# Term stores on other DMA queues, own tiles and maxima parts moved between engines, end reordered

**Trace summary.** One profiled execution on the slowest core, in us unless ns is written; L12 is line 12 of the kernel. 1 busy time (PEld: TensorE's weight loads), 2 busy tenths in 40 slices (PEclk: granted clock), 3 DMA queues, 4 the chain that ended last, 5 costly groups with the idle time before them and its releaser, 6 DMA issues.

```text
span 540.5 us, 8465 instructions
## 1 busy us (share of the span) xinstructions
PE 412.1 (76%) x2558; PEld 222.8 (41%) x2560; DVE 293.1 (54%) x690; ACT 240.0 (44%) x502; POOL 271.7 (50%) x247
## 2 busy tenths in 40 slices
PE   4999229628888888888888776479899988998800
PEld 1773004213333333333333465236555655655500
DVE  3747517617777777777761275913333332333345
ACT  1267216516666666666677333023333233333211
POOL 5578953056666666666512300055656666666332
PEclk9599659959999999999999785589999999999965
DMA  7536433464454444544534710022222222222074
GB/s 229 207 64 205 165 107 97 169 192 135 145 143 143 144 142 144 144 144 145 154 116 120 171 52 27 0 69 70 71 61 76 69 72 78 62 84 59 2 255 133
DMA packets 37807, 63.00 MB, mean 117 GB/s; under 512 B 7281, under 2 KB 20007, under 8 KB 37774
## 3 DMA queue, kind: packets, MB, share of 16 engines
q1 hardware_dynamic: 27358, 38.22, 22.6%
q0 software_dynamic: 9872, 23.84, 15.5%
q10 hardware_dynamic: 544, 0.53, 0.3%
HBM read 46.44 MB, written 18.01 MB: 119 GB/s over the span
## 4 chain that ended last, share of the span: by engine, by line
PE 50%; DVE 12%; DMA 11%; issue 11%; SPq 9%; ACT 5%; another core or an unknown queue 1%; POOL 0%; DVEq 0%; POOLq 0%; ACTq 0%
PE ps L1511 11%; PE ps L1374 9%; PE ps L1392 8%; PE ps L1521 6%; SPq L477 5%; DMA k_rows<-w_gu 4%; PE ps L1359 4%; ACT probs L660 3%; PE ps L1502 2%; PE ps L1378 2%; DVE x_sb L1206 2%; DMA x_sb<-in_x 2%; PE ps L1495 2%; DMA hT<-inv_rows 1%
## 5 line engine op out<-in xcount | busy, mean ns | idle before, releaser
L1016 DVE CUSTOM_DVE_ANT_0 junk<-ps,bias_t 128x1024 bf16<-128x1024 f32 x128 | 155.4, 1219 | 51.8 <-PE ps L1359 51.7
L660 ACT ACTIVATE probs<-ps 128x512 f32<-128x512 f32 x256 | 140.7, 601 | 94.7 <-DVE ps L1027 66.7
L1374 PE MATMUL ps<-q_st,k_st 122*128 122x512 bf16 x256 | 83.5, 394 | 30.8 <-DMA q_st<-m_row 27.9
L1392 PE MATMUL ps<-probs,v_st 128*32 128x256 f32 x1024 | 69.1, 387 | 19.3 <-issue 18.6
L1511 PE MATMUL ps<-w_gu,probs 128*128 x188 | 81.9, 559 | 0.0
L894 POOL DMA_INDIRECT probs<-xn_rows,bias_t x47 | 48.0, 1022 | 65.4 <-DVE bias_t L1177 50.5
L901 POOL DMA_INDIRECT z_rows<-probs,bias_t x47 | 48.0, 1021 | 51.4 <-DVE probs L1198 35.3
L759 POOL TENSOR_SCALAR bias_t<-dist,slopes 128x1920 f32<-128x1920 f32 x13 | 66.7, 5130 | 6.5 <-DVE mx L1016 6.1
L1191 DVE TENSOR_TENSOR probs<-probs,ps 128x224 f32<-128x224 f32 x47 | 18.2, 388 | 87.1 <-ACT probs L727 56.4
L1374 PEld LDWEIGHTS ps<-q_st,k_st 122*128 122x128 bf16 x256 | 21.3, 98 | 87.7 <-issue 59.8
L1521 PE MATMUL ps<-w_dn,probs 112*128 x188 | 48.4, 380 | 0.4 <-ACT probs L722 0.4
(11 more groups left out here) (196 smaller groups left out, 497.2 us busy)
## 6 DMA issues: line engine op xcount, KB each, us to landing
k_st<-k_rows SPq DMA_DIRECT2D x32, 192.0 KB, 3.1
qx<-q_rows SPq DMA_DIRECT2D x32, 128.0 KB, 2.7
w_gu<-in_gate_proj POOLq DMA_DIRECT2D x16, 224.0 KB, 4.1
w_gu<-in_up_proj POOLq DMA_DIRECT2D x16, 224.0 KB, 4.4
w_dn<-in_down_proj POOLq DMA_DIRECT2D x16, 224.0 KB, 5.0
q_st<-q_rows SPq DMA_DIRECT2D x16, 192.0 KB, 2.6
kx<-k_rows SPq DMA_DIRECT2D x32, 64.0 KB, 2.5
os_rows<-o_sb SPq DMA_DIRECT2D x14, 128.0 KB
```

What stands on the lines that cost most here:

```text
L660: act.activation(probs[:, j % 4, CH * ch:CH * ch + CH], ps_st[(NU * c + u) % 3], ACT.Exp).then_inc(exp_done, 1)
L1016: dve.tensor_tensor_reduce(junk[:, n % 2, :], ps_max[n % 2].rearrange("p b n -> p (b n)"), bias_t[:, g % 2, off:off + T], 1.0, -3.0e38, AL ...
L1374: last = pe.matmul(ps_st[n % 3], k_st[0:R_ALL, ch, s, j * P:j * P + P], q_st[0:R_ALL, s, CH * ch:CH * ch + CH], start=True, stop=not own)
L1392: last = pe.matmul(ps_o[32 * g:32 * g + 32], v_st[:, c % 2, j, :], probs[:, j % 4, QG * g:QG * g + QG], start=(j == 0), stop=(j == NT - 1))
```

**Starting point.**

| What | us |
|---|---|
| median of three runs (546.06 to 548.35) | 547.09 |
| the profiled execution's own time | 542.28 |
| span of its trace | 540.5 |
| TensorE busy, matmuls | 412.1 (76%) |
| VectorE / ScalarE / GpSimd busy | 293.1 / 240.0 / 271.7 |
| heads in the steady loop, 190.0 to 256.5: TensorE / VectorE / ScalarE / GpSimd busy of 66.5 | 59.16 / 52.42 / 45.28 / 40.52 |
| from 104.0 to 117.5: TensorE / VectorE / ScalarE busy of 13.5 | 0.53 / 1.32 / 0.63 |
| last head, 293 to 306: TensorE / VectorE / ScalarE busy of 13.0 | 8.93 / 2.84 / 8.54 |

**Task.**

```python
h = _layernorm(x) * (1 + ca) + sa
q = (einsum('bte,fe->btf', h, Wq) + bq) * d ** -0.5      # 16 heads of d = 16
k = einsum('bte,fe->btf', h, Wk) + bk
scores = einsum('bihd,bjhd->bhij', q, k) - slopes[:, None, None] * abs(pos_i - pos_j)
probs = softmax(scores)
out = einsum('bhij,bjhd->bihd', probs, v)
x = x + ga * (out @ Wo.T + bo)                           # then the experts, on a second layer norm
```

**Change tried.** Terms 0 to 3 of heads 2 to 7 are stored by ScalarE, two after each of its four evacuations of values. SyncE keeps terms 4 and 5 of those heads, now after the first maxima rows and the loads of head 2. All terms of heads 8 to 15 are stored by GpSimd, four in each of the steps 0, 1 and 2. ScalarE copies the transposed maxima to SBUF and GpSimd makes both bf16 rows; VectorE made the second row before. VectorE adds the bias of six own tiles of each head, not four. Expert loads start at step 7, not 1, so that seven experts are issued after the join of the heads. At the end the sums are inverted a step earlier, the first 14 heads are normalised inside the last step, and the projection of their part comes ahead of the last merge.

```diff
+C_EXP = 7
-OWN_DVE = (0, 2, 4, 6)
+OWN_DVE = (0, 1, 2, 3, 4, 6)
...
+        def store_term(eng, w, f, first, last, g):
+            rows, part = ((q_rows, Q_PARTS[g]), (k_rows, K_PARTS[g]))[w]
+            return eng.dma_start(rows[first:last, D * g:D * g + D, :],
+                                 qk_part[D * first - P * f:D * last - P * f, w, f, part, :])
... SyncE, before the loop
             load_st(0)
-            load_st(1)
-            store_terms(1, 0, 2, HT, range(6))
             sp.wait_ge(al_stored, 16)
             load_al(0)
+            load_st(1)
             load_al(1)
-            sp.wait_ge(qk_stored[1], 16 * 12)
... SyncE, step(c)
+                if c == H - 2:
+                    store_o(c - 1)
                 if 2 <= c + 1 < H:
+                    if c == 1:
+                        sp.wait_ge(qk_stored[1], 16 * 4)
+                    if c + 1 == HT:
+                        sp.wait_ge(qk_stored[2], 16 * 12)
...
                 if 2 <= c + 3 < H:
+                    if c == -1:
+                        sp.wait_ge(qk_terms, 16 * 8)
...
-                if c == 0:
-                    sp.wait_ge(qk_split, 8)
-                    store_terms(2, 1, HT, H, range(6))
-                    sp.wait_ge(qk_stored[2], 16 * 12)
+                if c == -1:
+                    sp.wait_ge(qk_split, 4)
+                    store_terms(1, 2, HT, (4, 5))
... ScalarE, after each evacuation of values
+                act.wait_ge(qk_second, 4)
+                for w in range(2):
+                    store_term(act, w, 0, 2, HT, g).then_inc(qk_terms, 16)
...
+            def part_rows(g):
+                act.wait_ge(mT_ready, g + 1)
+                if g >= 1:
+                    act.wait_ge(m_done, g)
+                act.copy(m_f[:], ps_m).then_inc(m_copied, 1)
+            part_rows(0)
... GpSimd
+            def split_rows(g):
+                pool.wait_ge(m_copied, g + 1)
+                if g >= 1:
+                    pool.wait_ge(m_in, 16 * R_M * g)
+                link(pool.tensor_copy(m_row[:, 0, :], m_f[:]))
+                pool.tensor_tensor(m_row[:, 1, :], m_f[:], m_row[:, 0, :], ALU.subtract).then_inc(m_done, 1)
... GpSimd, step(c)
+                if 1 <= c + 1 < H:
+                    split_rows(c + 1)
+                if 0 <= c and c + 3 < H:
+                    make_bias_p(c + 3)
+                if 0 <= c < 3:
+                    pool.wait_ge(qk_split, 8)
+                    for w in range(2):
+                        for g in (2 * c, 2 * c + 1):
+                            store_term(pool, w, 1, HT, H, g).then_inc(qk_stored[2], 16)
...
-                if c >= 1:
-                    load_expert(c - 1)
                 if c == H - 2:
                     join_heads()
+                for n in range(first_expert(c), first_expert(c + 1)):
+                    load_expert(n)
+            def first_expert(c):
+                return max(0, min(c, H - 3) - C_EXP) + max(0, c - H + 3) * 3
... VectorE, step(c)
                         own_tile(c, 2 * p)
+                        if 2 * p + 1 in OWN_DVE:
+                            own_tile(c, 2 * p + 1)
...
-                    if p == 1 and 0 <= c + 1 < H:
-                        rest_rows(c + 1)
-                    if c == H - 1 and p == 1:
+                    if c == H - 2 and p == 3:
                         invert_sums()
+                    if c == H - 1 and p == 2:
+                        normalise_last(H - 2)
                     if c == H - 1 and p == 3:
-                        normalise_last(H - 2)
+                        dve.wait_ge(att_in, 16 * 4)
+                        normalise(slice(0, P), 0)
+                        normalise(slice(0, P - 2 * D), 1)
... TensorE, end
             sum_pv(H - 1, 3)
-            merge_o(H - 1)
             pe.wait_ge(wo_done, 1)
             pe.wait_ge(att_done, 1)
             for t in range(3):
                 project_o(t, 0)
+            merge_o(H - 1)
```

More of the change, by code:

```diff
@@ L201, in adaln_block @@
         mx = sb("mx", [P, 2, NT])
+        m_f = sb("m_f", [NT, P])
         m_row = sb("m_row", [NT, R_M, P], BF16)
@@ L305, in adaln_block @@
         qk_stored = [sem(f"qk_stored{n}") for n in range(3)]
+        qk_terms = sem("qk_terms")
         mx_in = [sem(f"mx_in{s}") for s in range(2)]
@@ L319, in adaln_block @@
         mT_ready = sem("mT_ready")
-        m_part = sem("m_part")
+        m_copied = sem("m_copied")
         m_done = sem("m_done")
@@ L471, in store_head, with store_terms @@
                                  src).then_inc(qk_head[h], 16)
-            def store_terms(n, f, first, last, terms):
-                for w, (rows, parts) in enumerate(((q_rows, Q_PARTS), (k_rows, K_PARTS))):
+            def store_terms(n, first, last, terms):
+                for w in range(2):
                     for g in terms:
-                        sp.dma_start(rows[first:last, D * g:D * g + D, :],
-                                     qk_part[D * first - P * f:D * last - P * f, w, f, parts[g], :]).then_inc(qk_stored[n], 16)
+                        store_term(sp, w, 0, first, last, g).then_inc(qk_stored[n], 16)
             def load_max(g):
@@ L508, in _ @@
             sp.wait_ge(qk_split, 4)
-            store_terms(0, 0, 0, 2, (4, 5))
+            store_terms(0, 0, 2, (4, 5))
             sp.wait_ge(al_done, 1)
@@ L539, in step @@
                     load_al(c + 1)
-                if 0 <= c - 1 < H_LOOP:
+                if 0 <= c - 1 < H_LOOP - 1:
                     store_o(c - 1)
@@ L544, in step @@
                 if 2 <= c + 3 < H:
+                    if c == -1:
+                        sp.wait_ge(qk_terms, 16 * 8)
+                    if c + 3 == HT:
+                        sp.wait_ge(qk_stored[2], 16 * 12)
                     sp.wait_ge(max_used, NT * c + 2 * NT)
                     load_max(c + 3)
-                if c == 0:
-                    sp.wait_ge(qk_split, 8)
-                    store_terms(2, 1, HT, H, range(6))
-                    sp.wait_ge(qk_stored[2], 16 * 12)
+                if c == -1:
+                    sp.wait_ge(qk_split, 4)
+                    store_terms(1, 2, HT, (4, 5))
             steps(step)
@@ L646, in _ @@
                 evac_qk(n, Q1 + n - 4, (n - 4) // 2, 1, n % 2)
-                if n > 4:
+                if 4 < n < 7:
                     second_part(n - 1, (n - 5) // 2, 1, (n - 1) % 2)
+            def part_rows(g):
[4 more added lines that the diff above has]
+            part_rows(0)
+            second_part(6, 1, 1, 0)
             second_part(7, 1, 1, 1)
@@ L663, in step @@
                         evac_o(c - 1)
-                    if u == 3 and 0 <= c + 1 < H:
+                    if u == 3 and 1 <= c + 1 < H:
                         part_rows(c + 1)
@@ L673, in evac_o @@
                 act.copy(o_sb[:, h % 2, :], ps_o).then_inc(o_evac, 1)
[L675 to L680, removed]
             steps(step)
@@ L821, in _ @@
                     third_part(n - 1, (n - 5) // 2, 1, (n - 1) % 2)
+            def split_rows(g):
[4 more added lines that the diff above has]
+                pool.tensor_tensor(m_row[:, 1, :], m_f[:], m_row[:, 0, :], ALU.subtract).then_inc(m_done, 1)
+            split_rows(0)
             third_part(7, 1, 1, 1)
@@ L825, in _, with gate_signs, gate_sizes, gate_output @@
             pool.tensor_scalar(modc[:, 3, :], modc[:, 3, :], 1.0, None, ALU.add).then_inc(raw_mod, 1)
[L826 to L837, removed]
+            def gate_signs():
+                pool.wait_ge(act_evac, count(GATE, "act"))
+                link(pool.tensor_scalar(gsign[:], gates[:], 0.0, 2.0, ALU.is_ge, ALU.mult))
+                link(pool.tensor_scalar(gsign[:], gsign[:], -1.0, None, ALU.add))
+            def gate_sizes():
+                link(pool.tensor_tensor(gabs[:], gates[:], gsign[:], ALU.mult))
+                link(pool.tensor_scalar(gabs[:], gabs[:], GATE_MIN, None, ALU.max))
+            def gate_output():
+                link(pool.tensor_tensor(gates[:], gabs[:], gsign[:], ALU.mult))
+                pool.wait_ge(act_evac, count(WO, "act"))
+                pool.tensor_tensor(wo_sb[:], wT[:, 3], gates[:, 0:1, :].broadcast_to([P, KE, E]), ALU.mult).then_inc(wo_done, 1)
+            def add_o_bias():
+                link(pool.tensor_tensor(o_bias[:], o_bias[:], gates[:, 0, :], ALU.mult))
+                pool.wait_ge(xh_done, NT)
+                pool.tensor_tensor(x_sb[:], x_sb[:], o_bias[:].unsqueeze(1).broadcast_to([P, NT, E]), ALU.add).then_inc(xg_done, 1)
             def load_expert(n):
@@ L866, in step @@
                     make_bias_d(c + 3)
-                if c == 1:
+                if 1 <= c + 1 < H:
[4 more added lines that the diff above has]
+                    pool.wait_ge(qk_split, 8)
+                    for w in range(2):
+                        for g in (2 * c, 2 * c + 1):
+                            store_term(pool, w, 1, HT, H, g).then_inc(qk_stored[2], 16)
+                if c == 3:
```

(29 more changed lines are left out.)

**Estimate beforehand.** The prediction took SyncE's order, with term stores ahead of maxima rows, to bound the kernel at the start. Its terms, 22 (start) + 4 (loop) + 6 (end) = 32 us, led from 547 to 515 us, range 502 to 531.

**Outcome.** The edit saved 7.4% of the run time.

The kernel took 503.62 us (median of ten runs, 499.45 to 508.19) against 546.57 us (539.08 to 550.48). The ratio is 0.9256, with a 95% interval of 0.9193 to 0.9319, which is 40.7 of 546.57 us. Ratios and intervals in this document compare fast runs alone, so they differ a little from the quotients of the medians. The span of the profiled execution fell from 540.5 to 502.9 us, by 37.6.

The account below looks back on a forecast made before the run.

Parts of the forecast that it names:

- its term of 4: In the loop: maxima come 0.3 us a head earlier than before, 4 us over the 14 heads with maxima.
- its 6: At the end: the 8.04 us in which the inverted sums come back move under the last head; 6 us should show.
- The start: Up to the first heads: term stores leave SyncE's order, shortening two TensorE waits for maxima rows, 22 us on the path.
- the first wait: TensorE's 14.9 us wait ahead of head 0's first transposed scores: 9 us of it should go.
- ScalarE's issues and the crowded transfers: At the start: eight ScalarE stores, some 9 us, ahead of needed biases and parts, while all heads' bias rows are stored.
- The second wait: TensorE's wait ahead of head 2's first transposed scores: it should go whole, 13 us.
- a small subtraction taken from VectorE: In the loop: VectorE loses one small subtraction while gaining two additions of 0.294 us; no size of its own given.
- The row that the prediction rested on: Loop profile: VectorE stands idle 2.8 us a head before its maxima, 14.1 us over five heads.
- The strongest other side: Start stays where it was, two additions stretch 16 heads by 0.59 us each: 556 us; slower by over 0.5% given 0.04.

**Why the prediction was right in its total and wrong in two terms.**

**The main cause.** The kernel went from 546.57 to 503.62 us by two separate things. With the term stores moved off SyncE, and the later expert loads and gate work that go with it, it took 0.9715 of the time before (0.9663 to 0.9766), and the trace had head 3 19.45 us earlier. With the maxima rows alone changed it took 0.9746 (0.968 to 0.9812), and a head 11.86 us, not 13.31. Up to the transpose for head 15 the traces of these two save 18.35 and 16.76 us, together 35.1 of the 37.7 of the whole change there. By the ratios the two leave some 2% of the time over (0.9715 x 0.9746 is 0.947, against 0.9256). By the spans of the single traces they leave nothing: 23.1 and 19.3 us are more than the 37.6 of the whole. What lies behind head 15 took 254 to 259 us in the traces of these two kernels, before and after, with no order that fits the changes, and this rest was not settled.

The forecast was 515 us, in a range of 502 to 531. That 503.62 us lies in it is in part luck: the loop gained over 13 us more than its term of 4, and the end none of its 6.

**The start: right, though not in each part.** The prediction read two waits for maxima rows, of 14.9 and 13.0 us, as the price of SyncE's order, in which 24 term stores at about 1.2 us each stood ahead of small transfers that everything waits for. It took 22 us for them, and 20.15 came. The trace before bears the reading out: head 0's rows were finished at 56.81 us and SyncE placed them at 74.37, right behind the landing of its stores. For the first wait the prediction gave back 6 us for ScalarE's issues and the crowded transfers; 4.8 us of the wait were left, and the first transposed scores came 8.2 us earlier where 9 were forecast. Of the two reasons the trace shows the second: the chain runs through the store of the bias rows, which took 12.70 us and not 9.1, while the rows, finished at 61.49 us, waited for SyncE until 65.84. The second wait went, but a load for head 4 then took 8.24 us on the path while GpSimd's stores ran.

**The loop: right in direction, the wrong term and size.** The prediction took 0.77 us a head off TensorE for two additions, put some of it back for VectorE, and counted 0.3 us a head, 4 us in all. The two tiles are worth 0.13 us a head (11.86 against 11.73), which the total does not show: the full change with four own tiles took 502.74 us and with six 503.62. In the kernel before, six tiles alone made it slower, by 1.05% (0.31% to 1.79%).

What it missed is a line that it named only as a small subtraction taken from VectorE. The first value sums of a head waited for the finished maxima rows, and VectorE made the second row only between two maxima, so TensorE stood 1.38 us in each head. The change lets TensorE go as soon as ScalarE has copied the maxima out. Three more kernels tie the length of a head to this wait:

| Kernel | wait, us | head, us | head less wait |
|---|---|---|---|
| before | 1.38 | 13.31 | 11.93 |
| maxima rows alone changed | none | 11.86 | 11.86 |
| the same, GpSimd's rows later and waited for | 1.61 | 13.55 | 11.94 |
| six own tiles alone | 1.79 | 13.50 | 11.71 |

In the third VectorE has no row to make, and the gain is still gone: it was TensorE's wait and not VectorE's work. The last line shows what two tiles on VectorE do where the wait stands. They take work from TensorE, so that a head less its wait is as short as in the full change (11.73 us), but they make the wait 0.41 us longer, and a head 0.19 us.

The row that the prediction rested on could have told it. VectorE's idle time before its maxima, 14.1 us over five heads, was read as room in which further additions would be partly free. Near half of it was the echo of the stall, as TensorE delivers no scores while it stands: with the maxima rows alone changed it is 7.8 us, and after the whole change 5.2.

Why the sums have to wait at all lies in the program: the sums and the transposed maxima share a PSUM bank. The Trainium skill, page "PSUM — Partial Sum Buffer", section "PSUM bank collisions raise a hardware error", says that two engines must not access one bank of the same partitions in the same cycle. No run here shows such a collision; the traces show only what the wait costs.

**The end: wrong.** The prediction moved the 8.04 us in which the inverted sums come back under the last head, for 6 us. Measured from the last value sums of head 13 to the first projection, the end took 26.53 us before and 26.74 after. The first fault is that most of the 8.04 us already lay under the last head. The timeline of TensorE before:

```profile
301.24 1.07 PE L1392 MATMUL ps<-probs,v_st 128*32 128x256 f32 x16 [0.69 <-ACT probs L660]
...
306.14 2.90 PE L1417 MATMUL ps<-wo_sb,attT 128*128 128x256 f32 x6 [2.68 <-DVE attT L1050]
```

From the end of its last value sums to the projection there were 3.83 us, 2.68 of them idle for the normalised heads, so no more than 3.83 us could show. After, these are 4.49 us, all idle:

```profile
268.43 2.90 PE L1475 MATMUL ps<-wo_sb,attT 128*128 128x256 f32 x6 [4.49 <-DVE attT L1111]
```

The second fault is in the transfers. The chain of the kernel before has these lines:

```profile
293.90 1.90 DMA inv_rows<-sum_c
...
296.70 8.04 DMA hT<-inv_rows
```

The inverse was ready for its store 4.3 us earlier against head 13. But the store then took 4.95 us and not 1.90, behind 0.9 MB of loads just issued on the same queue, and the loads of the inverse 9.48 us and not 8.04. With the store issued ahead of those loads it took 1.92 us, yet the loads of the inverse took 11.57, and only 0.9 us came of it. Why the loads of the inverse took 9.48 us in the full change was not settled. So two steps failed: that the 8.04 us lay open on the path, and that a transfer issued earlier takes as long as it did.

**The strongest other side**, for 556 us, had the crowded start keep its place and both additions stretch each head. The start fell by 20 us; the additions do lengthen a head where the wait stands, by 0.19 us and not 0.59.

**What to carry to other kernels.**

Where a profile gives idle time of the bounding engine as "issue", with no releaser, look up which semaphores the program waits for there and which engine ended something within 0.1 to 0.2 us of the start: here such a wait, in each pass, was worth 1.45 us, and the work moved between engines 0.13. Let the reader of a shared bank copy it out and go, and do the arithmetic from the copy on an engine that has time. Small transfers that release the next stage should not stand behind bulk stores in one issuer's order, but a transfer issued earlier meets other traffic, so its old duration is not its new one.

**What the hardware showed that was not expected.**

A VectorE subtraction of 8 x 128 elements took 0.27 us with one operand in PSUM, though GpSimd's multiplication of 128 x 1920 elements had started 0.22 us ahead of it. With both operands in SBUF it took 3.23 to 3.59 us in the eleven heads in which that multiplication started 0.17 to 0.53 us ahead of it, and 0.27 to 0.28 us in the two in which GpSimd did nothing; the kernel was 4% slower. The Trainium skill, page "SBUF — State Buffer", section "Who interferes with whom", says that a tensor_tensor with both inputs in SBUF contends with GpSimd's reads, and that the order of issue decides which of the two is blocked. The trace agrees in who is held up, the later one, for 3.59 us in the head shown. All eleven ended about 3.76 us after the multiplication's start, some 1.4 us before the end of its span, which the profile gives only roughly; one that started 4.09 us into such a span took 0.28 us. On GpSimd itself the same subtraction took 0.42 us.
